# A transformer block on eight cores: the first feed-forward part as two chains of 512 tokens, in one program with the attention

### What is the reference?

```
x = x + ln(attention(ln(x)))          # 16 heads of 64, softmax over 1024 keys, output projection
x = x + ln(spike_ffn(ln(x)))          # below, on all 1024 tokens of a row
x = x + ln(linear_attention(ln(x)))   # no softmax: q (k^T v), over the 1024 tokens of a row
x = x + ln(moe(ln(x)))                # top 2 of 8 experts, 128 -> 512 (gelu) -> 128

spike_ffn(x):
    cont    = sigmoid(x @ enc_W + enc_b) @ s2c_W + s2c_b        # 128 -> 256 -> 64
    gates   = top 2 of softmax(tanh(cont @ rW1 + rb1) @ rW2 + rb2), scaled to sum 1
    experts = relu(cont @ We1[e] + be1[e]) @ We2[e] + be2[e]    # 8 experts, 64 -> 128 -> 64
    out     = sum over e of gates[e] * experts[e]
    decoded = sigmoid(sigmoid(out @ c2s_W + c2s_b) @ dec_W + dec_b)   # 64 -> 256 -> 128
    return layernorm(decoded) * ln_g + ln_b
```

### Which lines change?

Attention and feed-forward part become one program: each engine goes from the instructions of one straight to those of the other. In the last attention unit the first 512 tokens are projected, normalised, added and normalised again, the square root and its reciprocal by a series of small operations on GpSimd; the weights of the spike feed-forward part are split there too, and VectorE instead of GpSimd sums the last four key tiles, for both heads. Each half of the tokens has four PSUM banks of its own, and the orders of all engines run the two halves one behind the other. After the decoder the first half is normalised on GpSimd and ScalarE, the second on VectorE. The first layer of the last feed-forward part becomes one product in float32, and its weights are loaded later. In the diff's core, the lists of calls show the new order; of the old one they leave out the lines.

```diff
+                if n == LAST * PERIODS + 1:
+                    act.wait_ge(s["ffn_loaded"], 16 * FFN_LOADS)
+                    nc.scalar.copy(f.e1_hi[:, :, :], f.e1_raw[:, :, :])
+                elif n == LAST * PERIODS + 2:
+                    nc.scalar.copy(f.enc_hi[:, :], f.enc_raw[:, :])
+                    nc.scalar.copy(f.r1_hi[:, :], f.r1_raw[:, :])
+                    nc.scalar.copy(f.dec_bias[:, :], f.dec_b[0:M0, :]).then_inc(s["w_hi"], 1)
...
+                if kt == POOL_KEYS:
+                    dve.wait_ge(s["keys_added"], (HALVES - 1) * 7 + POOL_KEYS - 1)
+                wait(dve, s["last_keys"], kt - POOL_KEYS)
+                total = key_sum[(HALVES - 1) % 2][:, :, :]
+                nc.vector.tensor_tensor(total, total, probs[:, u % RING, :, :], ALU.add).then_inc(s["last_keys"], 1)
...
+            def prepare_small():
+                dve.wait_ge(s["w_hi"], 1)
+                nc.vector.tensor_tensor(f.enc_lo[:, :], f.enc_raw[:, :], f.enc_hi[:, :].bitcast(F32), ALU.subtract)
...
+            def prepare_experts():
+                nc.vector.tensor_tensor(f.e1_lo[0:M0, :, :], f.e1_raw[0:M0, :, :], f.e1_hi[0:M0, :, :].bitcast(F32),
+                                        ALU.subtract)
...
+                last = n - (HALVES - 1) * UNIT_PERIODS
+                if last == 3:
+                    dve.wait_ge(s["rooted"], 1)
+                    ch.link(add_residual(nc.vector, m.n[0], mine, [m.y[:, t, :] for t in range(TILES)]))
+                    tile_stats(nc, ch, m.n[0], mine).then_inc(s["var"][0], 1)
+                if last >= 2:
+                    add_last_keys(2 * last)
+                    add_last_keys(2 * last + 1)
+                for name in early:
                     fetch(name)
+                if last == 0:
+                    prepare_small()
+                    prepare_experts()
+                for name in late:
+                    fetch(name)
+                if last == 1:
+                    dve.wait_ge(s["mx_free"], in_mx[("token_proj", NORMAL)] + 1)
+                    tile_stats(nc, ch, m.n[0], [m.y[:, t, :] for t in range(TILES)]).then_inc(s["var"][0], 1)
+            dve.wait_ge(s["rooted"], 2)
+            normalise_tiles(nc.vector, m.n[0], mine, [m.xn[0][:, t, 0:P] for t in range(TILES)]).then_inc(s["xn"][0], 1)
...
+            ch = Chain(pool, s["pool_chain"])
+            for which in range(2):
+                pool.wait_ge(s["var"][0], which + 1)
+                inverse_root(nc.gpsimd, ch, m.n[0], TILES)
+                last = negative_shift(nc.gpsimd, ch, m.n[0], TILES)
+                if which == 0:
+                    ch.link(last)
+                    last = nc.gpsimd.tensor_copy(m.own_shift[:, 0, :], m.n[0].shift[:, 0:OWN_TILES])
+                last.then_inc(s["rooted"], 1)
...
+def inverse_root(api, ch, w, tiles):
+    var, half_var, square, z = (a[:, 0:tiles] for a in (w.mv[:, :, 1], w.scaled_var, w.square, w.rstd))
+    ch.link(api.tensor_scalar(half_var, var, EPS, ROOT_SCALE, ALU.add, ALU.mult))
+    ch.link(api.tensor_scalar(z.bitcast(I32), half_var.bitcast(I32), -0.5, ROOT_SEED, ALU.mult, ALU.add))
+    for step in ROOT_STEPS:
+        ch.link(api.tensor_tensor(square, z, z, ALU.mult))
+        ch.link(api.tensor_tensor(square, square, half_var, ALU.mult))
+        ch.link(api.tensor_scalar(square, square, step, None, ALU.subtract))
+        ch.link(api.tensor_tensor(z, square, z, ALU.mult))
...
+def add_residual(api, w, x, src):
+    for t, tile in enumerate(src):
+        last = api.scalar_tensor_tensor(out=x[t], in0=tile, scalar=w.rstd[:, t:t + 1], in1=x[t],
+                                        op0=ALU.mult, op1=ALU.add)
+    return last
...
-        A, B, C, D = ([ctx.enter_context(nc.psum_tensor(f"{name}_half{p}", [P, BANK], F32)) for p in R2]
-                      for name in "ABCD")
+        gates1_T = mixed[0][0:EXPERTS, 0:OWN]
+        A, B, C, D = zip(*([ctx.enter_context(nc.psum_tensor(f"{name}_half{p}", [P, BANK], F32)) for name in "ABCD"]
+                           for p in R2))
...
-        HID = [[C[0], D[0], D[1], A[1]], [C[0], D[0]]]
-        EOUT = [B[0], B[1], A[0]]
-        GATES = C[1]
-        ROWS = [D[1], A[1]]
+        logits0 = [A[p][:, 0:TILES * EXPERTS].rearrange("p (t e) -> p t e", t=TILES) for p in R2]
+        HID = [[B[p], C[p]] for p in R2]
+        ROWS = [[A[p], B[p], C[p]] for p in R2]
...
+            sp.wait_ge(s["x_turned"], 2)
             for e in range(EXPERTS):
+                sp.dma_start(w1[:, e, :], m.inputs["W1"][e]).then_inc(s["w1_loaded"], 16)
...
+            ch = Chain(pool, s["pool_ffn"])
+            pool.wait_ge(s["x_turned"], 1)
+            nc.gpsimd.memset(row_n[:, :], float(TOKENS)).then_inc(s["row_n"], 1)
             for k in range(1, PAIRS0):
                 pool.wait_ge(s["gated"], k + 1)
                 wait(pool, s["mixed"], k - 1)
+                nc.gpsimd.tensor_tensor(mixed[0][:, :], mixed[0][:, :], weighed[0][k % 2][:, :], ALU.add
                                         ).then_inc(s["mixed"], 1)
+            pool.wait_ge(s["var"][0], 3)
+            inverse_root(nc.gpsimd, ch, n[0], TILES)
+            negative_shift(nc.gpsimd, ch, n[0], TILES).then_inc(s["rooted"], 1)
+            pool.wait_ge(s["scaled"], 1)
+            ch.link(nc.gpsimd.tensor_tensor(post[0][:, :, :], post[0][:, :, :], over_tiles(w.ln_g), ALU.mult))
+            nc.gpsimd.tensor_tensor(post[0][:, :, :], post[0][:, :, :], over_tiles(w.ln_b), ALU.add
+                                    ).then_inc(s["post"], 1)
+            for which in range(2):
+                pool.wait_ge(s["var"][0], 4 + which)
+                inverse_root(nc.gpsimd, ch, n[0], TILES)
+                last = negative_shift(nc.gpsimd, ch, n[0], TILES)
+                if which == 0:
+                    ch.link(last)
+                    last = nc.gpsimd.tensor_copy(m.own_shift[:, 1, :], n[0].shift[:, 0:OWN_TILES])
+                last.then_inc(s["rooted"], 1)
...
             def own_hidden(k):
                 e, c = k // HC, k % HC
                 wait(pe, s["hidden1"], k - 3)
-                if c == 0:
-                    pe.wait_ge(s["w1_split"], e + 1)
                 out, cols = HID1[c][:, 0:OWN], slice(c * P, (c + 1) * P)
-                nc.tensor.matmul(out, w1_hi[:, e, cols], x1T_hi[:, :], start=True, stop=False)
-                nc.tensor.matmul(out, w1_hi[:, e, cols], x1T_lo[:, :], start=False, stop=False)
-                nc.tensor.matmul(out, w1_lo[:, e, cols], x1T_hi[:, :], start=False, stop=True
-                                 ).then_inc(s["hidden1_sum"], 1)
+                nc.tensor.matmul(out, w1[:, e, cols], x1T[:, :], start=True, stop=True).then_inc(s["hidden1_sum"], 1)
...
+            turn_x(0)
+            keep_warm(nc, m, C[1], 3)
+            encode(0)
+            keep_warm(nc, m, C[1], 2)
+            condense(0)
+            keep_warm(nc, m, C[1], 4)
+            route(0)
+            expert_hidden(0, 0)
+            expert_hidden(0, 1)
+            gate(0)
+            expert_hidden(0, 2)
+            expert_hidden(0, 3)
+            turn_x(1)
             expert_out(0, 0)
+            expert_hidden(0, 4)
+            expert_hidden(0, 5)
+            encode(1)
             expert_out(0, 1)
+            expert_hidden(0, 6)
+            expert_hidden(0, 7)
+            condense(1)
+            expert_out(0, 2)
+            expert_out(0, 3)
             turn_gates(0)
+            route(1)
+            expert_hidden(1, 0)
+            expert_hidden(1, 1)
+            gate(1)
             gate_rows(0, 0)
             gate_rows(0, 1)
+            expert_hidden(1, 2)
+            gate_rows(0, 2)
+            expert_hidden(1, 3)
+            gate_rows(0, 3)
+            expert_out(1, 0)
+            expert_hidden(1, 4)
+            expert_hidden(1, 5)
+            expert_out(1, 1)
+            expert_hidden(1, 6)
+            spread(0)
+            expert_hidden(1, 7)
+            expert_out(1, 2)
             turn_gates(1)
+            decode(0)
             expert_out(1, 3)
+            for k in range(PAIRS0):
+                gate_rows(1, k)
             spread(1)
             decode(1)
+            pe.wait_ge(s["decoded"], 2)
+            keep_warm(nc, m, D[1], 12)
+            pe.wait_ge(s["root"][1], 1)
+            keep_warm(nc, m, D[1], 8)
+            add_gram(0)
             own_queries()
+            pe.wait_ge(s["root"][1], 2)
+            keep_warm(nc, m, D[1], 8)
+            pe.wait_ge(s["root"][1], 3)
+            keep_warm(nc, m, D[1], 4)
+            add_gram(1)
             linear()
             keep_warm(nc, m, C[0], 7)
+            pe.wait_ge(s["root"][0], 1)
             keep_warm(nc, m, C[0], 7)
+            pe.wait_ge(s["root"][0], 2)
             keep_warm(nc, m, C[0], 3)
             turn_own()
+            keep_warm(nc, m, C[0], 3)
+            pe.wait_ge(s["x1T"], 1)
+            pe.wait_ge(s["w1_loaded"], 16 * EXPERTS)
...
+            take_x(0)
+            encode(0)
```

(175 more changed lines are left out.)

676 lines of the change are left out of this document (239 added, 437 removed).

### What does the profiler show before the change?

How to read it: one execution, slowest core, us unless ns; L and a number is a source line. 1 busy time by engine, 2 the same in 40 slices (tenths; PEclk the granted TensorE clock), 3 DMA queues, 4 the chain that set the end, 5 groups by cost and what they waited for, 6 DMA issues and landing times. The chain is left out here.

```text
span 501.9 us, 7259 instructions; the slowest of 8 cores (499.1 to 501.9 us)
## 1 busy us (share of the span) xinstructions
PE 465.2 (93%) x2679; PEld 244.8 (49%) x2679; DVE 283.1 (56%) x520; ACT 265.5 (53%) x407; POOL 316.3 (63%) x183
## 2 busy tenths in 40 slices
PE   6999999999999999899999999999995699958995
PEld 2554445544454454444444544544552454514795
DVE  6475565655556465465655675566248445494533
ACT  3856555554654555465564555545436565352554
POOL 3548786878777988788899779797754923000000
PEclk9799999999999999999999999999996799979998
DMA  3200000201001010114101001001007600000000
GB/s 99 48 12 1 2 23 11 59 1 33 27 17 33 2 30 2 31 21 62 33 3 33 23 0 35 2 21 23 1 0 169 166 1 1 2 0 1 0 3 10
DMA packets 31575, 13.06 MB, mean 26 GB/s; under 512 B 17450, under 2 KB 28468, under 8 KB 31540
## 3 DMA queue, kind: packets, MB, share of 16 engines
q1 hardware_dynamic: 31540, 12.60, 11.2%
HBM read 12.34 MB, written 0.19 MB: 25 GB/s over the span
## 5 line engine op out<-in xcount | busy, mean ns | idle before, releaser
L992 POOL TENSOR_TENSOR key_sum<-key_sum,probs 128x1024 f32<-128x1024 f32 (+1 forms) x96 | 223.2, 2325 | 44.0 <-ACT probs L633 35.1
L777 DVE TENSOR_REDUCE maxima<-mx 128x2 f32<-128x1024 f32 x120 | 146.9, 1224 | 122.8 <-PE mx L337 122.7
L633 ACT ACTIVATE probs<-scores 128x1024 f32<-128x1024 f32 x128 | 124.4, 1023 | 76.0 <-PE scores L382 63.8
L403 PE MATMUL pv<-probs,v 128*64 128x512 f32 x512 | 123.8, 605 | 0.0
L337 PE MATMUL mx<-ka,q_hi 64*128 64x512 f32 x248 | 63.6, 509 | 1.7 <-ACT ka L589 1.2
L403 PEld LDWEIGHTS pv<-probs,v 128*64 128x64 f32 x512 | 31.1, 136 | 54.6 <-issue 50.8
L382 PE MATMUL scores<-q_hi,kd_hi 64*128 64x512 f32 x256 | 54.1, 418 | 0.0
L382 PE MATMUL scores<-q_hi,kd_lo 64*128 64x512 f32 x256 | 50.7, 390 | 0.0
L382 PE MATMUL scores<-q_lo,kd_hi 64*128 64x512 f32 x256 | 50.6, 390 | 0.0
L337 PEld LDWEIGHTS mx<-ka,q_hi 64*128 64x128 f32 x248 | 23.5, 185 | 44.9 <-issue 22.9
L992 POOL TENSOR_TENSOR key_sum<-probs 128x1024 f32<-128x1024 f32 (+1 forms) x16 | 36.8, 2302 | 10.2 <-ACT probs L633 10.2
(11 more groups left out here) (338 smaller groups left out, 651.3 us busy)
## 6 DMA issues: line engine op xcount, KB each, us to landing
inv_sum<-inv_sums SPq DMA_DIRECT2D x28, 128.0 KB, 3.0
w_raw<-in_L_ffn_W_dram SPq DMA_DIRECT2D x8, 256.0 KB, 6.4
w<-in_L_ffn_W_dram SPq DMA_DIRECT2D x8, 256.0 KB, 7.5
w_raw<-in_L_attn_W_qkv_dram SPq DMA_DIRECT2D x8, 128.0 KB, 2.2
sum_cols<-row_sum SPq DMA_DIRECT2D x56, 1.0 KB, 1.7
x<-in_L_attn_data_dram SPq DMA_DIRECT2D x4, 128.0 KB, 3.2
probs<-in_L_attn_W_qkv_dram SPq DMA_DIRECT2D x2, 256.0 KB, 5.4
w_out<-in_L_attn_W_out_dram SPq DMA_DIRECT2D x1, 512.0 KB
```

Source lines behind the costliest of these rows:

```text
L403: last = nc.tensor.matmul(pv[HALF[h], :], v[:, kt, cols], probs[:, u % RING, h, :], start=kt == 0, stop=kt == KEY_TILES - 1)
L633: nc.scalar.activation(probs[:, u % RING, :, :], scores[u % 2][:, :, :], ACT.Exp, scale=HD ** -0.5).then_inc(s["exp_done"], 1)
L777: nc.vector.tensor_reduce(maxima[:, i // 2, :, i % 2], mx[:, :, :], X, ALU.max).then_inc(s["mx_free"], 1)
L992: nc.gpsimd.tensor_tensor(key_sum[half % 2][:, heads, :], old, probs[:, u % RING, heads, :], ALU.add).then_inc(s["keys_added"], 1)
```

### What were the times without the change?

| | |
|---|---|
| time, median of 3 (lowest to highest) | 506.53 us (502.79 to 506.79) |
| the profiled execution's own time | 503.67 us |
| its span, slowest core | 501.9 us |
| TensorE busy | 465.2 us (93%) |
| GpSimd busy | 316.3 us (63%) |
| VectorE busy | 283.1 us (56%) |
| ScalarE busy | 265.5 us (53%) |

### Did it help?

Change in run time: +2.6%.

With the change the kernel takes 517.5 us (median, 516.69 to 518.25) and the kernel before, on the same chip, 504.88 us (502.79 to 506.79). The ratio is 1.0256, with a 95% interval of 1.0226 to 1.0287: the kernel became 12.6 us slower. (The 506.53 us further up is the median of three runs; this one is of four.) Runs in which the cores of a die show a lower granted clock and take some per cent longer are left out of all medians and ratios here. The spans of the two profiled executions, 501.9 and 516.5 us, are 14.6 us apart.

A forecast was written before the change was run, and what follows sets the result against it. Behind the attention, dependent work was taken as the bound. The terms 7 - 1 + 1.5 - 2.5 gave 5 us gained, with about 1 us more where the two programs met: 500 us, range 491 to 509.

The forecast's parts named there:

- the tail: Normalisations from second decoder sigmoid to Gram products: VectorE waits for GpSimd's first-half chains, estimated 16 us for 14.8, 1 us lost.
- The first 512 tokens early: Normalised during the last attention unit, encoder starting near 378.5 us, 16 us earlier; second decoder sigmoid at 432.5 us, 7 us gained.
- The own queries and the split of the last activations: Own queries leave the path, 1 us gained; the split of the last activations too, 0.5 us gained.
- The last feed-forward part: Three products become one full-precision product of 256 columns: estimated 0.08 us more in each of 32 steps, 2.5 us lost.
- The way to slower that was named: TensorE's clock falls to 1.2 GHz through encoder and experts, VectorE's work delays last attention unit: about 514 us; slower: 0.13.

The follow-up runs named there:

- both changes of order: Against the changed kernel: second half first on TensorE, VectorE and ScalarE behind the decoder, and VectorE's last key sums, denominators and projection before GpSimd waits; 508.6 us.

### Why was the prediction wrong?

**The main cause.** The kernel became 12.6 us slower (517.5 us for 504.9) because behind the decoder the second half of the tokens stands in the queues of VectorE, ScalarE and TensorE behind operations that wait for GpSimd's results of the first half. From the second decoded sigmoid to the Gram sum the kernel took 26.8 us in place of 16.6, 10.2 of the 14.7 us that the stages of the two profiles differ by. With the order alone changed, so that the second half goes first, and with every operation kept, this stage took 17.4 us and the kernel 510.0 us: 7.5 us are the order's. On four of the eight cores the second sigmoid came some 2.6 us later, with the decoder at 1.2 GHz, and the Gram sum no later: there too the tail waited for the first half.

**The step that failed: the tail.** The prediction said that VectorE would wait there for GpSimd's chains of small operations, and put 16 us for 14.8, one us lost. The mechanism was right and its size was not: from the second sigmoid to the second half's Gram products, as the prediction counts, the slowest core took 26.0 us. It saw one wait where there are four in a row: VectorE 1.5 and 2.55 us, ScalarE, where the second half's root ran 2.4 us late behind a scaling of the first half that had waited 4.31 us for GpSimd, and TensorE, which had the first half's Gram products, the own queries and 12 warm-up products in front. With TensorE's order alone moved the kernel took 515.2 us, 2.3 us less, so the larger part is VectorE's and ScalarE's.

**The first 512 tokens early: 7 us gained.** This was wrong by 10 us, as much as the tail: 3.4 us were lost up to the second sigmoid, counted from the last exponential. The first half's encoder was to start at 378.5 us and started at 385.7, and the second half's at 392 us and started at 398.7; from there on the prediction was nearer, 54 us from the first half's encoder to the second sigmoid where 57.4 were measured. One reason is VectorE's queue again: the last two key tiles were summed until 376.9 us, behind a wait for GpSimd, though their exponentials were there at 370.2. With the sums put ahead of that wait the tokens are added 6.1 us earlier, and the kernel takes 515.5 us, only 2.0 us less, which is not clear of noise; what holds the second half then was not taken apart, so most of this step's miss stays open. From the second half's encoder to the second decoded sigmoid the kernel took 44.5 us; before, when both halves went side by side, 42.7 us. The first half, decoded 14 us ahead at 428.9 us, did not make the second faster. The prediction did say that little of a start 16 us earlier would reach the end; nothing of it did.

**The own queries and the split of the last activations: 1.5 us gained.** About right: the stage from the Gram sum to the last feed-forward part fell from 12.3 to 10.9 us.

**The last feed-forward part: 2.5 us lost.** Right, though the 0.08 us a step had no row behind it. The step rose from 0.80 to 0.88 us, the stage from 30.9 to 33.3. With three products again, on top of both changes of order, the stage took 30.9 us; but the kernel took 510.5 us, no less than without them (508.6). While GpSimd split the weights for them, VectorE's three sums of weighed experts took 3.4 us in place of 2.1, and the second sigmoid came later.

**The way to slower that was named: 514 us.** Its outcome came about, but by another road than it told. The last attention unit was not delayed: its last exponential ended at 366.7 to 370.6 us on the eight cores, and at 367.5 to 370.4 before. The granted clock did fall, to 0.83 from 410 to 430 us, a mean between the two levels of 1.2 and 2.4 GHz, where it had been 1.00; but from the second half's encoder to the second sigmoid the slowest core lost only 1.7 us, and the change of order won back 7.5 us with the same products. On four other cores that stretch was some 4 us longer than before, which the wait for GpSimd hid.

**What stays open.** With both changes of order the kernel takes 508.6 us, still about 4 us more than before. The last feed-forward part has 2.5 us of it. From the second half's encoder to the second sigmoid it takes 45.7 us, as a mean over the eight cores, where it took 42.6 before. A lower clock in the second half's decoder (3.78 us for 2.05 on four of the eight cores) is part of that; why the rest takes longer, with the second half alone behind the first, was not taken apart, nor what sets the clock on one core and not on another.

### What carries over to other kernels?

Where two chains share engines that work in order, a wait in a shared queue can become a wait of both: try the chain that ends last first in each queue, and let the one with slack wait; here that was worth 7.5 us with no operation changed. A chain that is ahead gains nothing unless its last operations are also done ahead; here the first half was decoded 14 us early, but was normalised for the Gram sum only 1.6 us ahead of the second (461.0 and 462.6 us). When work moves to another engine, look at what stands behind the wait for its result, and not only at how long the result takes. And read a stage on all the cores before subtracting it from another run's: here one stage differed by 2.6 us between the cores of one execution.

### What did the hardware show that was not expected?

GpSimd's small operations became five to six times longer while VectorE summed keys. Timeline of the kernel after, in the last attention unit:

```profile
366.45 0.20 POOL L1093 TENSOR_SCALAR scaled_var<-mv 128x4 f32<-128x4 f32 x1
366.47 2.57 DVE L897 TENSOR_TENSOR key_sum<-key_sum,probs 128x1024 f32<-128x1024 f32 x2 [1.02 <-POOL key_sum L1060]
366.73 1.04 POOL L1094 TENSOR_SCALAR rstd_half<-scaled_var 128x4 int32<-128x4 int32 x1
...
367.86 1.25 POOL L1096 TENSOR_TENSOR square<-rstd_half 128x4 f32<-128x4 f32 x1
...
369.19 0.20 POOL L1097 TENSOR_TENSOR square<-square,scaled_var 128x4 f32<-128x4 f32 x1
```

An operation on 128 x 4 numbers takes 0.20 us alone; two of the same series take 1.04 and 1.25 us beside VectorE's two sums of 128 x 1024 (2.57 us, 1.2 to 1.3 us each). The Trainium skill, in "GPSIMD Engine Reference", 1. Specifications, says that GpSimd shares its SBUF interfaces with VectorE and contends with VectorE instructions that have two SBUF inputs. These rows agree: the sums read two tensors, and the long operations last about as long as one sum. Here the wait was about 1 us for each operation that met a sum. It also goes the other way: with three products in the last feed-forward part, VectorE's sums of weighed experts took up to 1.25 us in place of 0.69 while GpSimd split weights.

Not every VectorE instruction with two such inputs did this, though. Timeline of the kernel after, in the tail:

```profile
455.94 1.16 DVE L1114 SCALAR_TENSOR_TENSOR x<-post_half,rstd_half,x 128x128 f32<-128x128 f32 x4
456.21 0.19 POOL L1094 TENSOR_SCALAR rstd_half<-scaled_var 128x4 int32<-128x4 int32 x1
```

These four additions read two tensors of 128 x 128 from SBUF each, and GpSimd's operations beside them kept their 0.19 to 0.20 us. So it is in all eight cores of this kernel and of the five experiments: none of the 192 small operations of GpSimd's series that ran mostly beside such an addition took over 0.21 us, while the 91 that ran beside VectorE's TENSOR_TENSOR sum of weighed experts took 0.52 to 0.72 us. In these traces two SBUF inputs alone do not make the wait; the operation counts too.

TensorE's clock changed with the orders too. The Gram products of both halves, 16 in all, took 3.70 us with the order of all three engines changed behind the decoder (3.6 to 3.7 on all eight cores), at a granted clock of 0.54 (nearly all of it 1.2 GHz); before they took 2.02 us at 1.00 (2.4 GHz). In that run TensorE had stood idle among its warm-up products for 2.38 us ahead of 450.12 us and for 1.60 us ahead of 455.16 us. The 8 products behind the first gap took 3.44 us at 0.54, the 4 behind the second 1.04 us at 1.00, so the gaps alone do not say why the clock was low over the Gram products; that is not shown. The gain of an earlier start on TensorE is partly given back in this way, and the sum of terms in the prediction had no place for it.
